# A block of zeros multiplied in TensorE's pauses in the opening and between the last batch's scores

## The edit

A helper multiplies NONE by itself into PO a given number of times; nothing reads the product. It is called seven times in the opening and in the tail: 48 times ahead of the wait for the first weights, 32 times after each of two stages of the opening, 40 times in the wait for KB, behind a wait for the ninth signal of the VectorE steps that lead to KB (L1539 in the second half), 16 times after the output projection, 4 or 6 times after each of the last batch's first 22 score pairs, and 16 times after these.

```diff
+            def keep_busy(n):
+
+                eng.wait_ge(s_room[0], 2)
+                for _ in range(n):
+                    pe.matmul(PO[:, 0:P], NONE[:, :], NONE[:, :], start=True, stop=True)
+
             def opening(b, n):
                 norm(b)
+                keep_busy(32)
                 eng.wait_ge(s_w[0], ALL_LOADED)
                 project(b, "k")
                 project(b, "v")
                 project(b, "r")
                 norm(n)
+                eng.wait_ge(s_nd[0], upto(b, s_nd, 9))
+                keep_busy(40)
                 output(b)
+                keep_busy(16)
                 project(n, "k", range(2))
...
                 for i in range(16):
                     query_scores(a, i)
+                    keep_busy(4)
                 maxima_rows(a, 0)
                 for i in range(16, 22):
                     query_scores(a, i)
+                    keep_busy(6)
+                keep_busy(16)
                 for step in range(5):
...
+            keep_busy(48)
             eng.wait_ge(s_w0[0], FIRST_LOADED)
...
             energies(1)
+            keep_busy(32)
             opening(0, 1)
```

## What the kernel has to compute

```
h = (x * softmax(tanh(x @ W1 + b1) @ W2 + b2 over the tokens)) ...        # token pooling
h = h + attn(layernorm(h))   # RWKV block: k, v, r projections, a scan over the tokens (wkv),
                             # output projection Wo, then a feed-forward with 1,024 hidden units
h = h + ffn(layernorm(h))    # router: the 512 tokens with the highest gate of each batch,
                             # 16 heads of softmax attention among them, scattered back
```

## The kernel as it stood

| | before |
|---|---|
| device time, median of 3 (lowest to highest) | 1014.84 us (1013.95 to 1015.02) |
| profiled execution, its own time / its span | 1016.2 us / 1014.4 us |
| PE busy, DVE busy, ACT busy | 812.6 us (80%), 611.9 us (60%), 405.5 us (40%) |
| granted TensorE clock, mean of the span | 0.859 |
| granted clock, 80 to 100 us / 130 to 150 us | 0.50 / 1.00 |
| granted clock, 920 to 940 / 940 to 960 / 960 to 980 us | 0.50 / 0.50 / 0.80 |
| a pair of score products at 919.20 us: PE busy / PE idle before it | 0.80 us / 0.34 us |

### Profiler output for the unedited kernel

How to read it: one execution, slowest core, us unless ns; L and a number is a source line. 1 busy time by engine, 2 the same in 40 slices (tenths; PEclk the granted TensorE clock), 3 DMA queues, 4 the chain that set the end, 5 groups by cost and what they waited for, 6 DMA issues and landing times.

```text
span 1014.4 us, 9451 instructions
## 1 busy us (share of the span) xinstructions
PE 812.6 (80%) x3428; PEld 440.0 (43%) x3428; DVE 611.9 (60%) x1082; ACT 405.5 (40%) x527; POOL 101.6 (10%) x105
## 2 busy tenths in 40 slices
PE   5660998868988878877999889877999958886894
PEld 3330546554753353214536455214537443452223
DVE  1899858776127775896434777896435762119401
ACT  2252264414232212694442222684441407550381
POOL 1110000003000100400020010400020003020002
PEclk9785899887987798789989989779989987985598
DMA  8000000010100011000020000000020000020001
GB/s 295 1 0 0 1 0 1 21 62 16 27 1 1 2 39 49 22 1 21 1 21 1 24 1 24 22 1 22 1 21 1 24 24 23 21 21 3 1 4 21
DMA packets 19804, 21.23 MB, mean 21 GB/s; under 512 B 4269, under 2 KB 17319, under 8 KB 19504
## 3 DMA queue, kind: packets, MB, share of 16 engines
q1 hardware_dynamic: 15920, 16.42, 5.1%
q0 software_dynamic: 3840, 4.22, 2.5%
HBM read 11.96 MB, written 10.78 MB: 22 GB/s over the span
## 4 chain that ended last, share of the span: by engine, by line
PE 51%; DVE 26%; ACT 10%; issue 9%; DMA 2%; POOL 1%; SPq 0%; DVEq 0%; POOLq 0%; ACTq 0%
PE PA L678 9%; PE PA L666 8%; PE PA L632 7%; DVE NM L1671 6%; PE PO L771 4%; PE PA L656 3%; PE PA L643 3%; PE PC L699 3%; PE PC L734 3%; PE PC L802 2%; PE PC L754 2%; ACT PR L1158 2%; PE PC L581 2%; DVE STATS L1389 2%; PE PA L709 1%
## 5 line engine op out<-in xcount | busy, mean ns | idle before, releaser
L1671 DVE TENSOR_REDUCE NM<-PC 128x2 f32<-128x1024 f32 x128 | 150.2, 1217 | 132.0 <-PE PC L734 132.0
L666 PE MATMUL PA<-MA,WKF 128*128 128x512 f32 x256 | 138.7, 680 | 9.6 <-DVE EE L1601 7.8
L678 PE MATMUL PA<-WVF,VR 128*128 128x256 f32 x512 | 119.4, 391 | 0.0
L678 PEld LDWEIGHTS PA<-WVF,VR 128*128 128x128 f32 x512 | 99.1, 196 | 19.9 <-issue 6.8
L734 PE MATMUL PC<-KS,QS 64*128 64x512 f32 x256 | 71.6, 585 | 37.0 <-DVE NM L1671 28.0
L754 PE MATMUL PC<-QS,KS 64*128 64x512 f32 x256 | 68.3, 566 | 33.4 <-ACT PR L1158 17.5
L1111 ACT ACTIVATE V<-PA 128x512 f32<-128x512 f32 x64 | 38.1, 596 | 112.6 <-PE PA L666 112.6
L666 PEld LDWEIGHTS PA<-MA,WKF 128*128 128x128 f32 x256 | 50.2, 210 | 68.6 <-issue 56.3
L754 PEld LDWEIGHTS PC<-QS,KS 64*128 64x128 f32 x256 | 26.5, 217 | 109.8 <-ACT PR L1158 52.7
L1158 ACT ACTIVATE PR<-PC 128x1024 f32<-128x1024 f32 x64 | 62.3, 1028 | 26.9 <-PE PC L754 26.8
L464 POOL TENSOR_TENSOR RS<-VE,HALF 128x4 f32<-128x4 f32 x16 | 16.3, 1017 | 552.2 <-DVE VE L1612 377.0
(11 more groups left out here) (223 smaller groups left out, 1324.9 us busy)
## 6 DMA issues: line engine op xcount, KB each, us to landing
HXS<-in_x SPq DMA_DIRECT2D x4, 1024.0 KB, 5.7
out_tokens<-XA SPq DMA_DIRECT2D x8, 512.0 KB, 3.0
SEL<-kept_d SPq DMA_DIRECT2D x4, 512.0 KB, 3.7
WKF<-in_w_kf SPq DMA_DIRECT2D x1, 1024.0 KB, 8.2
WVF<-in_w_vf SPq DMA_DIRECT2D x1, 1024.0 KB, 10.2
WK<-in_w_k SPq DMA_DIRECT2D x2, 256.0 KB, 8.7
WV<-in_w_v SPq DMA_DIRECT2D x2, 256.0 KB, 8.7
WO<-in_w_o SPq DMA_DIRECT2D x1, 512.0 KB, 11.3
```

Source lines behind the costliest of these rows:

```text
L666: m = pe.matmul(dst, WKF[:, c, P * block:P * block + P], MA[:, c, TQ * q:TQ * q + TQ], start=c == 0, stop=c == CH - 1)
L678: m = pe.matmul(dst[:, C * j:C * j + C], HID[:, f, P * t:P * t + P], WVF[:, f, :], start=f == 0, stop=f == NF - 1)
L1671: dve.tensor_reduce(NM[:, t, 2 * j:2 * j + 2], src, AX.X, ALU.max, negate=True).then_inc(s_nm[0], 1)
```

## A guess before measuring

The prediction took TensorE's clock, at half rate after long pauses, as what could be won. About 4.3 us from the opening and about 6 us from the tail gave 1004.5 us, range 999.5 to 1011.5 us.

## On the chip

Change in run time: -0.39%.

| | before | after |
|---|---|---|
| device time, median of 20 (lowest to highest) | 1014.55 us (1006.09 to 1017.94) | 1008.36 us (1005.40 to 1017.71) |
| ratio to before, 95% interval | | 0.9961 (0.9944 to 0.9978) |
| profiled execution, own time / span | 1016.2 / 1014.4 us | 1007.06 / 1005.0 us |
| TensorE matmuls / busy | 3428 / 812.6 us | 3712 / 818.3 us |
| mean granted clock of the span | 0.859 | 0.881 |

The kernel is faster by 0.39%: 0.0039 x 1014.55 = 4.0 us, and by its interval 2.2 to 5.7 us. (The medians lie 6.2 us apart; the means of the two sets of 20 runs, 1013.85 and 1009.74 us, lie 4.1 us apart, close to the ratio.) Single runs of one kernel spread by about 12 us, and the two profiled ones differ by more (9.4 us of span) than the ratio says; so where the time went is read stage by stage, and what a change is worth to the whole is taken from the ratios.

What follows compares the result with a forecast made beforehand.

Steps and rivals of the forecast that it cites:

- the tail's 6 us: Tail: five softmax steps gain 7 us and the last sixteen products give back about 0.7 us, about 6 us in sum.
- The clock's worth in the opening: Opening: zero products raise TensorE's clock before real work, saving about 4.3 us in sum.
- the first transposes: Opening: the first sixteen transposes, on the chain at 3.68 us, save about 1.5 us with the clock raised before them.
- the k projection: Opening: starts slowly, but VectorE is busy 15.07 of the 16 us around it, so at most 0.9 us.
- the forty products in the wait for KB: Opening: they end before KB is ready, and the output projection behind them saves 2.7 us.
- the sixteen behind the projection: Opening: sixteen zero products after the output projection stand before real work and cost about 0.8 us.
- Zeros between the tail's score pairs raise the clock, at a cost of some tenths: Tail's score pairs: until the clock rises, 0.80 + 0.40 us a pair costs some tenths; faster scores win nothing there.
- Seven microseconds in the five softmax steps: Tail: TensorE's share of each step on the chain falls from about 3.4 to 2.0 us, 1.4 us a step, 7 us.
- the clock would hold because later steps keep it without fillers: Tail's softmax steps: the raised clock was expected to stay up behind the zeros; no separate size given.
- The way to the slower side: Opening and tail: clock does not rise or falls again, each filler costs 0.10 us; about 1020.5 us, chance of slower 0.06.

## Looking back

### Why the prediction was right in its sign and wrong in its size

**What decided the outcome.** The kernel became 4.0 us faster (2.2 to 5.7 us) because of the zeros in the opening, ahead of real work; those in the tail gave nothing that the runs show. With the opening's groups alone the kernel took 0.9932 of the time before (0.9901 to 0.9962), 6.9 us less, and with the tail's groups alone 1.0027 (0.9996 to 1.0057), no difference that the interval shows. The intervals of the opening alone and of the whole change (0.9944 to 0.9978) overlap, so the tail's groups are not shown to do harm either. With the opening's groups and only some of the tail's it took 0.9933 and 0.9945. In the traces of before and after the gain has two large parts: 3.8 us in the opening, where the zeros raise TensorE's clock, and 5.2 us in the unchanged stage behind it. The first is traced to the zeros; why the second comes with them stays open.

The forecast was 1004.5 us, 10.3 us below the 1014.84 us then known: 4.3 us from the opening and about 6 us from the tail. The direction came, and less than half of the gain. The step that failed is the tail's 6 us; the traces show 0.4 us. That the whole came close to the opening's 4.3 us is partly luck, as the forecast held nothing for the unchanged stage.

**The clock's worth in the opening: right in size, not in every run.** The forecast said that the first transposes would save about 1.5 us; they went from 3.68 to 1.97 us, and the first layer behind them began 1.3 us earlier (13.00 to 11.69 us). It gave the k projection at most 0.9 us, VectorE being busy around it: the chain left that stage 0.4 us earlier still. It gave the forty products in the wait for KB 2.7 us: it compared 9.71 us for 30 of the projection's 32 products with a row of the same columns as all 32, and so came out a little low; with these forty alone the same 30 took 6.74 us, and 3.0 us were won between KB and the feed-forward. It charged 0.8 us for the sixteen behind the projection: they cost 0.9 us. Sum 4.3 us; traced 3.8 us. The first of these is not certain: in two of the five traces with all the opening's groups the same transposes took 3.54 and 3.57 us, the clock being at 0.52 while they ran, and the feed-forward began at 146.6 and 146.5 us instead of 145.0 to 145.3. Nor is it shown that such local gains reach the whole one for one: the forty alone gave a ratio of 0.9993 (0.9969 to 1.0018).

Ahead of the forty products TensorE had idled for 30 us; the clock was 0.50 up to 99.1 us and 1.00 for the projection (window, length, busy, clock, DMA share, GB/s):

```profile
95.00:99.10 4.10, 4.01 (x38) 0.50 0.00 0
99.30:106.60 7.30, 7.30 (x36) 1.00 0.01 2
```

The Trainium skill, "TensorE: Matmul & The Clock Gate", section "What's actually happening", says that "the default state is throttled, and activity releases the throttle". In the forty products the trace agrees. In the tail's first sixteen score pairs it does not: TensorE was busy for 20.29 of 20.50 us and the clock stayed at 0.50; there the measurement decides.

**Zeros between the tail's score pairs raise the clock, at a cost of some tenths: the step that failed.** The forecast let the clock rise in the first pairs and counted a few tenths until then. It stayed at half through all sixteen pairs, though TensorE had work nearly all the time:

```profile
902.30:922.80 20.50, 20.29 (x98) 0.50 0.00 0
```

At half clock a pair and its four zeros took 0.72 + 0.54 = 1.26 us, and VectorE's maxima, which had set the pace with 18.27 / 16 = 1.14 us, had to wait. From the first pair to the transposes of the maxima it took 21.21 us (902.24 to 923.45) where it had taken 19.25 (911.35 to 930.60): 2.0 us lost. The time from there to the first key product grew from 8.22 to 8.97 us. With the groups of four taken out, this stage was back at 19.33 us and the clock rose just the same later on.

**Seven microseconds in the five softmax steps: wrong in size.** The steps, from the first key product to the second transposes of the maxima, took 23.26 us instead of 27.06, 3.8 us less. Part even of that is not the zeros' doing: with no zeros in the tail the steps took 24.34 us in another run, their clock having risen without them. Over all traces they took 22.3 to 23.4 us with the groups of six and of sixteen ahead of them and 23.8 to 27.1 without: some 2 us, for 2.0 + 0.75 us of cost. The forecast took one profile of before, with the clock at half to the end of the steps, for the rule:

```profile
938.80:965.80 27.00, 23.02 (x76) 6.86 (x76) 12.78 (x11) 10.74 (x12) 0.00 (x0) 0.50 0.00 1
```

It also said that the clock would hold because later steps keep it without fillers. It fell again twice within the steps:

```profile
928.90:935.40 6.50, 5.44 (x49) 1.00 0.01 3
935.60:942.20 6.60, 5.68 (x20) 0.50 0.00 0
942.40:952.50 10.10, 6.86 (x38) 1.00 0.01 2
952.70:955.90 3.20, 3.20 (x16) 0.50 0.00 0
```

What follows the steps took 0.8 us longer (49.32 us; before, 48.52). So the tail as a whole went from 124.23 to 123.87 us, where 6 us were forecast.

**What the forecast didn't have: the unchanged middle.** From the first feed-forward to the last batch's attention the code is the same, yet the five traces with all the opening's groups took 735.7 to 735.9 us four times and 739.3 once, and the three without the early groups 740.6, 741.1 and 744.0. TensorE's busy time there fell with it (624.5 to 616.5 us with the change). The gain sits in one stretch, from a group of feed-forward products (tile WKF) to the transposes of tile GC, before and after (window, length, busy, clock, DMA share, GB/s):

```profile
342.34:400.60 58.26, 46.27 (x151) 0.85 0.13 38
337.58:389.77 52.19, 40.08 (x150) 0.97 0.13 42
```

That is 6.1 us less, of which 0.9 us is given back elsewhere in the stage. In the other traces with the opening's groups this stretch took 52.2 us three times (once in the trace of 739.3 us, which lost its time elsewhere) and 53.9 once, with the tail's groups alone 59.1 and with the forty alone 56.0. So the same work met a higher clock; why the opening's zeros bring this, and which of the groups does, was not settled. The forty in the wait for KB alone did not bring it in their trace, whose unchanged stage took 740.6 us.

**The way to the slower side** that the forecast named, a clock that does not rise while each filler costs 0.10 us, came true in the sixteen pairs of the tail, where it charged 16 x 0.07 = 1.1 us and 2.0 us were lost, and in the first three of the six pairs behind them; then the clock rose. (Its terms add up to 1020.8 us, not to the 1020.5 us that it gave.)

### What to carry to other kernels

Fill a pause of TensorE with dummy products where it is otherwise idle, where real work on the chain follows, and in one unbroken group that ends as that work becomes ready: forty products of 4.4 us turned a 9.7 us projection into 7.4 us. Check the whole time too: these forty alone won 3.0 us on the spot, and the whole showed no gain clear of its spread. Do not put zeros between short products that keep pace with another engine while the clock is at half: there they are on the path, and here sixteen groups of four cost 2.0 us without moving the clock. Before pricing a stage by its clock in one profile, look at a second one: this tail, with unchanged code, took 121.4 to 124.2 us.

### What the runs showed of the hardware

In these traces it depended on where the clock stood whether a mixture of short products ran at full clock. The same sixteen score pairs with four zero products each ran at 0.50 throughout with TensorE busy for 20.29 of 20.50 us (two further traces took as long, 21.2 us), and at 1.00 throughout with it busy for 13.12 of 17.30 us, when an unbroken group of forty had raised the clock just before; the latter is one trace. And a gain of 3.8 us ahead of a long unchanged stage came with 5.2 us more inside that stage, whose 2,741 products took TensorE 8 us less; one stretch of it was 6.1 us shorter, at a clock of 0.97 instead of 0.85.
